# Row maxima of the second attention: 13 jobs a head group over windows of 512 keys, in place of 16 over windows of 401

### Which function is being tuned?

```python
q = x @ w_q + b_q            # x: 16 x 256 x 128
k = context @ w_k + b_k      # context: 16 x 1601 x 96
v = context @ w_v + b_v
q = q.reshape(B, Lq, N_HEADS, HEAD)
...
scores = jnp.einsum('bqhd,bkhd->bhqk', q, k) * scale
weights = jax.nn.softmax(scores, axis=-1)
out = jnp.einsum('bhqk,bkhd->bqhd', weights, v).reshape(B, Lq, D)
return out @ w_o + b_o
```

### What does the change do?

A job of the maxima now covers 512 keys of two heads (one whole bank for each), where it covered 401 keys (four windows that shared their end keys). Three such windows leave 65 keys; the thirteenth job takes these for both pairs of heads and both query tiles, in eight matmuls of 65 columns and one reduction over eight stretches of 65. A group so has 13 jobs, one for each tile of keys, where it had 16. The maxima lie in memory by query tile, parity and pair.

```diff
-    MJ = 4 * QT * 2
+    MJ = 13
...
-    WIN = NK // 4 + 1
+    WIN = 512
+    LEFT = NK - 3 * WIN
...
-        mx4 = sb("mx4", [P, QT, H1, 4])
-        mneg = sb("mneg", [P, QT, H1])
+        mx4 = sb("mx4", [P, QT, 2, H1 // 2, 4])
+        mneg = sb("mneg", [P, QT, 2, H1 // 2])
...
-                return 4 * g + 2 * (n // 8), n // 4 % 2, n % 4
+                return g, n
...
-            def maxima(b, par, visit, h, q, c, opens, job, buf):
+            def maxima(b, par, visit, g, n, opens, job, buf):
...
-                for odd in range(2):
-                    r = slice(ROWS * odd, ROWS * odd + GUARD)
-                    ins = t.matmul(buf[:, 512 * odd:512 * odd + WIN], qs[par][r, h + odd, q * P:q * P + P],
-                                   ks[par][r, h // 2, (WIN - 1) * c:(WIN - 1) * c + WIN], start=True, stop=True)
+                whole = n < MJ - 1
+                for m in ((n // 3,) if whole else range(4)):
+                    pair, q = 2 * g + m % 2, m // 2
+                    at, c, w = (0, n % 3, WIN) if whole else (LEFT * m, 3, LEFT)
+                    for odd in range(2):
+                        r = slice(ROWS * odd, ROWS * odd + GUARD)
+                        ins = t.matmul(buf[:, WIN * odd + at:WIN * odd + at + w], qs[par][r, 2 * pair + odd, q * P:q * P + P],
+                                       ks[par][r, pair, WIN * c:WIN * c + w], start=True, stop=True)
                 ins.then_inc(work_ready, 1)
...
-            def maxima(b, par, visit, h, q, c, opens, job, buf):
+            def maxima(b, par, visit, g, n, opens, job, buf):
                 dve.wait_ge(work_ready, job + 1)
-                both = buf[:, :].rearrange("p (i w) -> p i w", i=2)[:, :, 0:WIN]
-                v.tensor_reduce(mx4[:, q, h:h + 2, c], both, AX.X, ALU.max).then_inc(work_read, 1)
+                both = buf[:, :].rearrange("p (o w) -> p o w", o=2)
+                if n < MJ - 1:
+                    m, c = n // 3, n % 3
+                    v.tensor_reduce(mx4[:, m // 2, :, 2 * g + m % 2, c], both, AX.X, ALU.max).then_inc(work_read, 1)
+                else:
+                    left = both[:, :, 0:4 * LEFT].rearrange("p o (q i w) -> p q o i w", q=QT, i=2)
+                    v.tensor_reduce(mx4[:, :, :, 2 * g:2 * g + 2, 3], left, AX.X, ALU.max).then_inc(work_read, 1)
...
-                st.link(v.tensor_reduce(mneg[:, :, :], mx4[:, :, :, :], AX.X, ALU.max, negate=True))
-                rest = mneg[:, :, :].rearrange("p q (h o) -> p q o h", o=2)
+                rest = mneg[:, :, :, :]
+                st.link(v.tensor_reduce(rest.rearrange("p q o h -> p (q o h)"),
+                                        mx4[:, :, :, :, :].rearrange("p q o h c -> p (q o h) c"), AX.X, ALU.max, negate=True))
```

More of the change, by code:

```diff
@@ L2048, in work @@
                     pe.wait_ge(work_read, job - 1)
-            def maxima(b, par, visit, h, q, c, opens, job, buf):
+            def maxima(b, par, visit, g, n, opens, job, buf):
                 if opens and not (isinstance(visit, int) and visit == 1):
-                    pe.wait_ge(kq_in[par][h // 4], 16 * 2 * 2 * len(PAIRS) * (visit - 1))
+                    pe.wait_ge(kq_in[par][g], 16 * 2 * 2 * len(PAIRS) * (visit - 1))
                 work(job)
-                for odd in range(2):
-                    r = slice(ROWS * odd, ROWS * odd + GUARD)
-                    ins = t.matmul(buf[:, 512 * odd:512 * odd + WIN], qs[par][r, h + odd, q * P:q * P + P],
-                                   ks[par][r, h // 2, (WIN - 1) * c:(WIN - 1) * c + WIN], start=True, stop=True)
+                whole = n < MJ - 1
[6 more added lines that the diff above has]
+                                       ks[par][r, pair, WIN * c:WIN * c + w], start=True, stop=True)
                 ins.then_inc(work_ready, 1)
```

### What did one profiled run look like?

One profiled execution on the slowest core, in us unless ns is written; L12 is line 12 of the kernel. 1 busy time (PEld: TensorE's weight loads), 2 busy tenths in 40 slices (PEclk: granted clock), 3 DMA queues, 4 the chain that ended last, 5 costly groups with the idle time before them and its releaser, 6 DMA issues. The chain is left out here.

```text
span 2943.0 us, 61087 instructions
## 1 busy us (share of the span) xinstructions
PE 2435.4 (83%) x19797; PEld 1266.0 (43%) x19797; DVE 2219.5 (75%) x8233; ACT 2102.0 (71%) x3547; POOL 1247.5 (42%) x1593
## 2 busy tenths in 40 slices
PE   7958888888888888668786589999999999999638
PEld 5735555555555555535422123333333333333337
DVE  8739878887887888446555989999999999994313
ACT  5759889888898988614322078888888888889325
POOL 1438777777777777613100502232222222200154
PEclk9979899989988998889898599999999999999669
DMA  8820000000000000091430224444344334330222
GB/s 241 266 76 12 13 15 13 14 13 13 17 20 13 15 13 13 8 308 36 60 118 32 79 43 100 101 102 101 90 95 101 87 92 94 94 64 2 59 92 67
DMA packets 163461, 205.77 MB, mean 70 GB/s; under 512 B 78588, under 2 KB 131106, under 8 KB 163126
## 3 DMA queue, kind: packets, MB, share of 16 engines
q1 hardware_dynamic: 152774, 161.80, 21.9%
q0 software_dynamic: 10352, 39.92, 4.0%
HBM read 135.19 MB, written 66.60 MB: 69 GB/s over the span
## 5 line engine op out<-in xcount | busy, mean ns | idle before, releaser
L2143 ACT ACTIVATE pb<-sps 128x512 f32<-128x512 f32 (+1 forms) x1664 | 891.9, 597 | 232.8 <-PE sps L2085 224.8
L2166 DVE TENSOR_REDUCE mx<-wps 128x2 f32<-128x802 f32 x1024 | 949.6, 988 | 49.8 <-PE wps L2058 35.0
L1076 DVE MAX8 cand<-sc 128x8 f32<-128x46 f32 (+1 forms) x4480 | 604.0, 199 | 138.3 <-issue 78.2
L2100 PE MATMUL ops<-pb,va 128*9 128x256 f32 x6656 | 516.4, 382 | 11.0 <-ACT ot L2149 7.2
L852 PE MATMUL scores<-ctxT,qT 97*128 97x512 f32 (+1 forms) x1024 | 437.2, 576 | 80.5 <-ACT sc L964 69.5
L852 PEld LDWEIGHTS scores<-ctxT,qT 97*128 97x128 f32 x1024 | 206.6, 212 | 318.4 <-issue 218.5
L1942 POOL COPY va<-XX 128x128 f32<-128x128 f32 (+1 forms) x208 | 49.9, 292 | 661.0 <-PE ops L2100 653.2
L735 POOL TENSOR_TENSOR prf<-sc,prf 128x1601 f32<-128x1601 f32 x64 | 229.7, 3589 | 127.0 <-ACT prf L971 127.0
L827 PE MATMUL misc<-diag,prs 128*128 128x128 f32 (+1 forms) x1664 | 238.0, 300 | 7.0 <-issue 6.1
L735 POOL TENSOR_TENSOR prs<-sc,prs 128x1601 f32<-128x1601 f32 x64 | 230.7, 3604 | 16.8 <-ACT prs L971 13.9
L2058 PE MATMUL wps<-FO,Y 56*128 56x401 bf16 x1024 | 187.8, 357 | 51.3 <-DVE mx L2166 36.4
(11 more groups left out here) (406 smaller groups left out, 3914.2 us busy)
## 6 DMA issues: line engine op xcount, KB each, us to landing
FO<-keys SPq DMA_DIRECT2D x392, 50.0 KB
XX<-keys SPq DMA_DIRECT2D x392, 50.0 KB
ctxn<-in_ctx_dram SPq DMA_DIRECT2D x32, 576.0 KB
keys<-kpb POOLq DMA_DIRECT2D x42, 400.2 KB, 3.7
toep<-kernpad SPq DMA_DIRECT2D x8, 2048.0 KB, 14.9
values<-s_vs SPq DMA_DIRECT2D x16, 832.0 KB, 6.0
XX<-values SPq DMA_DIRECT2D x16, 832.0 KB, 4.9
keysf<-s_kf SPq DMA_DIRECT2D x16, 800.5 KB, 3.8
```

The costliest lines, as they stand in the source:

```text
L1076: st.add(v.max(cand[s % 2][:, 8 + n:8 + n + 7 * NP + 1:NP], sc[s % 4][:, c:c + w]))
L2100: ins = t.matmul(ops[VW * i:VW * i + DH1 + 1, 0:S], va[par][0:kn(kt), kt, 4 * g + i, :], pb[(UNITS * g + 2 * kt + i % 2) % 8][0:kn(kt), i ...
L2143: nc.scalar.activation(pb[(UNITS * g + u) % 8][0:rows_, :, :], sps[(UNITS * g + u) % SB][0:rows_, :, :], ACT.Exp).then_inc(p_ready, 1)
L2166: v.tensor_reduce(mx4[:, q, h:h + 2, c], both, AX.X, ALU.max).then_inc(work_read, 1)
```

### What were the times without the change?

| what | value |
|---|---|
| time, median of 3 runs | 2946.61 us (2945.46 to 2954.35) |
| span of the profiled execution | 2943.0 us (its own time is not listed apart from the three runs) |
| TensorE busy, 2100 to 2300 us of the span | 189.71 of 200 us, granted clock 1.00 |
| VectorE busy, same stretch | 188.28 of 200 us |
| ScalarE busy, same stretch | 170.40 of 200 us |
| maxima reductions (L2166) | 1024, 949.6 us, mean 988 ns |
| exponentials (L2143) | 1664, 891.9 us |
| TensorE's weight loads for maxima waiting for VectorE, 1850 to 2600 us | 77.9 us, 170 times |
| ScalarE waiting for scores, same stretch | 104.2 us, 213 times |

### What did the forecast say?

Three engines nearly level, with VectorE's 1.13 us a job pacing each tile: 0.4 us less in some 60 groups (24 us, less with result and guard jobs) and about 1 us ahead, together about 22; 2925 us, range 2908 to 2939.

### Did it help?

Change in run time: -1.4%.

| what | before | with the change |
|---|---|---|
| median | 2950.48 us of 4 runs (2945.46 to 2959.37) | 2912.49 us of 4 runs (2910.5 to 2913.21) |
| ratio | 1 | 0.9859, 95% interval 0.9829 to 0.989 |
| span of the profiled execution | 2943.0 us | 2911.2 us (2913.21 us, its own time) |
| second attention, from VectorE's first write to the first statistics of the last mixture | 1133.1 us | 1092.5 us |
| one batch (reciprocal to reciprocal) | 66.44 us | 63.81 us |

The ratio and its interval are given as recorded; the two medians alone give 0.9871. The second attention lost 40.6 us: some 30 middle groups at 0.93 us make 28, some 14 pairs of the others at 0.77 us make 11, and the maxima ahead of the first batch 0.3, together some 39. The profiled execution's span fell by 31.8 us only, because the unchanged code ahead of it took 9.1 us longer in this execution.

What follows compares the result with a forecast made beforehand.

Steps and rivals of the forecast that it cites:

- That unevenness was the loss: Second attention, before: two jobs in three of 13 tiles put VectorE behind, TensorE waits for a buffer, ScalarE runs dry.
- VectorE's fixed cost: VectorE's reductions: elements about 0.83 of 0.90 us; full job 1.13, small one 0.6, so 14.2 us, 0.2 less a group.
- Every tile's pace is VectorE's 1.13 us, and a group 12 x 1.14 + 1.2 = 14.9 us: Second attention's groups: VectorE just above ScalarE's 1.08 us a tile; 14.9 us a group against 15.32, 0.4 less.
- The small tile and TensorE's sum: Thirteenth job: eight short matmuls perhaps 0.45 us, its tile about 1.2 us; TensorE's sum 14.7 us a group after 14.8.
- Less in the groups with guard and result: Some 60 groups with maxima beside them gain 24 us, off less in those with guard and result jobs.
- these maxima ahead: Maxima ahead of the first batch, by VectorE alone: 80 x 0.90 against 5 x 14.2, about 1 us gained.
- The way to the other side: TensorE's short matmuls cost 1 us or more, buffer waits starve ScalarE: 15.5 us a group, 2957 us; slower given 0.07.

### Why was the prediction right in its direction, and where it was too small?

The measured time is 2912.49 us after 2950.48; I had said 2925, with 2908 to 2939 as the range, and a gain of some 22 us where 38 came (34 beside the 2946.61 us that I started from). The direction and the loss were read rightly; the time lies near the lower end of the range, because the pace of a group was taken from the wrong engine.

**The main cause.** With one job in every tile of keys, TensorE no longer waits for VectorE to free a buffer in the middle groups. They fell from 15.32 to 14.39 us. Of these 0.93 us, 0.70 were TensorE waiting for VectorE: when VectorE was made to read only 281 of 401 scores, with the 16 jobs and all of TensorE's work kept, the group took 14.62 us. The last 0.23 us lie in TensorE's own sequence, which has 13 jobs in place of 16: neither the kernel of 14.62 nor the change (14.39, and still 14.39 when its VectorE reads were cut from 512 to 401) waits for VectorE there. With some 30 middle groups the 0.93 us make 28 of the 40.6 us that the second attention lost. That it is the spacing, and not the number of jobs or their elements, was shown the other way round: the changed kernel's 13 jobs, dealt out with two in three tiles and none in three others, took 16.43 us a middle group and 2994.88 us in all, with no other change.

**That unevenness was the loss: right.** In the three tiles of two jobs TensorE waited 0.18 to 0.23 us each, ScalarE then stood dry for 0.35 to 0.39 us, and VectorE, which needs 0.90 us a job, was given one every 1.05 us or so in the single tiles and could not work ahead. Its 14.4 us of work so took 15.32. But unevenness is not a matter of the place within a tile: moving the second job behind the values matmuls gave 2953.57 us, no gain (ratio 0.9989), as the next tile's job then waited. Nor is it one of elements: with three whole jobs cut in halves within their tiles the kernel took 3000.69 us, since the second half had to wait 0.40 to 0.48 us for a buffer that VectorE was still reading.

**VectorE's fixed cost: right.** I took 0.07 us a job beside the elements, so 1.13 us for a whole job; measured 1.13, and 0.72 in place of 0.6 for the small one. VectorE's work fell from 14.40 to 14.28 us, nearly nothing, as said.
**"Every tile's pace is VectorE's 1.13 us, and a group 12 x 1.14 + 1.2 = 14.9 us": this is the step that failed.** The pace was TensorE's 1.09 us (0.55 values, 0.23 scores, 0.31 the job). VectorE falls 0.04 us behind in each tile, some 0.5 us over twelve; the two buffers hold that, and it is made good in the small job, which takes VectorE 0.72 us in a tile of 1.02. Twelve tiles of 1.09 and that one make 14.10 us; of the other 0.29, 0.20 are TensorE's wait for ScalarE's copy of the output sums at the group's end. So the buffers average over the group, and the group is not the sum of the slower engine's time in each tile. That cutting VectorE's reads left the middle group at 14.39 us, and that narrower matmuls (401 columns) took it to 14.05 us, shows that TensorE sets it.

**The small tile and TensorE's sum were oversized.** I gave eight short matmuls 0.45 us and the tile 1.2; they take 0.21 and it takes 1.02 (2181.99 to 2183.01). A whole job costs 0.31 and not 0.34. I had TensorE's sum "nearly as before" (14.8 to 14.7 us); where TensorE does not wait for VectorE, a middle group has 14.62 us with the 16 jobs and 14.39 with the 13.

**Less in the groups with guard and result: right.** These two gained 0.77 us together, 0.39 each, where a middle group gained 0.93. VectorE is still the limit there: with reads of 401 in place of 512 scores they took 32.68 us in place of 35.03 (and the maxima ahead of the first batch, which are VectorE's alone, 65.8 in place of 75.0), and the kernel 2874.32 us. The change gave these maxima ahead 0.3 us (I had said about 1).

**The way to the other side**, eight short matmuls of 1 us and more and a starved ScalarE, did not happen: ScalarE has 26 activations without a gap in 14.25 us, where it had gaps of 0.35 to 0.39 us before.

### What carries over to other kernels?

When a producer that works in program order shares two buffers with a consumer of nearly equal speed, deal the jobs out one to each step of the main loop, and choose their number to fit the loop before their size. A consumer that is a few per cent slower than the step does no harm while the lag of one round fits in the buffers and a lighter job lets it catch up; a second job in one step, even half a job, did harm here wherever VectorE was that close (with its reads cut to 281 scores it no longer made TensorE wait). A third buffer would be the other way out; it was not tried. Read which engine paces from the distance between starts in a plain stretch, then shrink one engine's work at a time: here that parted 0.70 us of waiting from 0.23 us of work, and showed that middle groups, other groups and the maxima ahead of the first batch have different limits.

### What did the runs show of the hardware that I had not expected?

- The two matmuls of a job run beside each other. The next operation starts 0.31 us after a pair of 512 columns and 0.21 us after a pair of 256 (the kernel with jobs cut in halves): 512 more columns in 0.10 us are 0.20 ns a column, half a cycle at the granted clock of 1.00 (2.4 GHz, 0.42 ns). The Trainium skill (TensorEngine Tiling (Array Packing), section Key Properties) says that tiles operate independently of each other; the trace agrees, as the two use rows 0 to 55 and 64 to 119. Two jobs of 401 columns back to back take 0.46 us, less than twice the 0.27 us of one; eight matmuls of 65 columns with their weight loads take 0.21 us.
- The reductions from PSUM start every 0.65 us for 562 elements, 0.90 for 802 and 1.13 for 1024: about 1.04 ns an element and 0.07 us beside them, though each of them waits for a semaphore and raises one.
- The code ahead of the second attention is the same in all these kernels, but the stage began between 1614.3 and 1639.1 us in their profiled executions. The change's began 9.1 us later than that of the kernel before. The two that began first (1614.3 and 1618.5 us) had a mean granted clock of 0.96 and 0.97 from 1500 to 1600 us, the six others 0.84 to 0.86, so less of that stretch at the higher level (2.4 GHz, against 1.2). Ahead of it, from 1440 to 1460 us, TensorE was busy 7 to 8 of 20 us in the kernel before and with the change, and both had a clock of 0.50; why the one then came back further than the other is open. Such differences hide or feign some ten us in the span of a single execution of this kernel, so that a stage is best compared from its own first instruction.
